# Macaron block: two sets of TensorE transposes done by block transfers and VectorE, with a reordered schedule

**Profile.** One profiled execution on the slowest core, in us unless ns is written; L12 is line 12 of the kernel. 1 busy time (PEld: TensorE's weight loads), 2 busy tenths in 40 slices (PEclk: granted clock), 3 DMA queues, 4 the chain that ended last, 5 costly groups with the idle time before them and its releaser, 6 DMA issues.

```text
span 200.0 us, 2981 instructions
## 1 busy us (share of the span) xinstructions
PE 193.4 (97%) x1033; PEld 163.4 (82%) x1033; DVE 132.8 (66%) x306; ACT 96.1 (48%) x189; POOL 51.5 (26%) x58
## 2 busy tenths in 40 slices
PE   7799999999999999999999979999999999999994
PEld 2698887888888888888998858998888888888894
DVE  3748777997879977688699677593773532355522
ACT  2458463869318762687755666312563201433200
POOL 4259795000469900499000200002000000000000
DMA  5990000062000020000200000000000011000011
GB/s 149 343 337 27 0 0 2 0 243 102 0 0 0 3 52 0 2 2 3 52 0 3 0 2 0 3 0 2 0 0 3 0 52 52 0 3 0 0 52 52
DMA packets 4830, 7.72 MB, mean 39 GB/s; under 512 B 848, under 2 KB 3280, under 8 KB 4560
## 3 DMA queue, kind: packets, MB, share of 16 engines
q1 hardware_dynamic: 4368, 7.15, 10.6%
q10 hardware_dynamic: 448, 0.39, 0.7%
HBM read 5.97 MB, written 1.05 MB: 35 GB/s over the span
## 4 chain that ended last, share of the span: by engine, by line
PE 93%; DVE 3%; DMA 1%; ACT 1%; issue 0%; DVEq 0%; ACTq 0%
PE ring L1000 55%; PE acc L1000 35%; PE acc L1040 2%; DMA residual<-x_in 1%; DVE hidden_T L815 1%; DVE bn L731 1%; PE acc L1158 1%; PE acc L1048 1%; DVE gated L809 0%; ACT hidden_T L576 0%; DVE probs_T L935 0%; DVE mean_var L734 0%; DVE normed_T L839 0%; DVE residual L895 0%; ACT normed_T L618 0%
## 5 line engine op out<-in xcount | busy, mean ns | idle before, releaser
L1000 PE MATMUL ring<-normed_T,w_split 128*128 128x512 f32 (+1 forms) x408 | 90.4, 379 | 0.3 <-DVE normed_T L839 0.3
L1000 PEld LDWEIGHTS ring<-normed_T,w_split 128*128 128x128 f32 x408 | 72.6, 188 | 14.6 <-issue 1.1
L569 ACT ACTIVATE gated<-ring 128x512 f32<-128x512 f32 x40 | 23.8, 597 | 52.3 <-PE ring L1000 50.9
L1000 PE MATMUL acc<-w_split,hidden_T 128*128 128x512 f32 (+1 forms) x247 | 45.4, 334 | 0.0
L809 DVE TENSOR_TENSOR gated<-gated,ring 128x512 f32<-128x512 f32 x34 | 23.3, 686 | 30.5 <-PE ring L1000 30.2
L1000 PEld LDWEIGHTS acc<-w_split,hidden_T 128*128 128x128 f32 x247 | 38.4, 189 | 5.6 <-DVE w_split L929 0.4
L815 DVE TENSOR_TENSOR hidden_T<-gated,hidden_T 128x512 fp32r<-128x512 f32 x32 | 23.2, 726 | 1.8 <-ACT hidden_T L576 1.4
L576 ACT ACTIVATE hidden_T<-gated 128x512 fp32r<-128x512 f32 x32 | 20.1, 628 | 5.9 <-DVE gated L809 5.5
L1000 PE MATMUL ring<-normed_T,expand_split 128*128 128x512 f32 x96 | 22.9, 392 | 0.0
L1000 PEld LDWEIGHTS ring<-normed_T,expand_split 128*128 128x128 f32 x96 | 17.7, 188 | 3.6
L886 DVE TENSOR_TENSOR residual<-residual,acc 128x256 f32<-128x256 f32 x24 | 10.0, 415 | 15.2 <-PE acc L1000 15.1
(11 more groups left out here) (91 smaller groups left out, 192.7 us busy)
## 6 DMA issues: line engine op xcount, KB each, us to landing
raw<-w_in SPq DMA_DIRECT2D x7, 256.0 KB, 3.9
w_raw<-expand_in SPq DMA_DIRECT2D x1, 1152.0 KB, 5.2
w_raw<-w_in SPq DMA_DIRECT2D x1, 1024.0 KB, 7.2
out<-residual SPq DMA_DIRECT2D x8, 128.0 KB, 1.7
residual<-x_in SPq DMA_DIRECT2D x6, 128.0 KB, 6.7
w_raw<-proj_in SPq DMA_DIRECT2D x1, 512.0 KB, 6.1
normed<-normed SPq DMA_DIRECT2D x4, 128.0 KB, 2.2
residual<-x_in ACTq DMA_DIRECT2D x2, 128.0 KB, 2.9
```

The source lines that it names most:

```text
L569: nc.scalar.activation(gated[:, n % GATE_BUFS], ring_bank(s), ACT.Silu if s[0] == "up" else ACT.Gelu).then_inc(act_ready, 1)
L1000: return nc.tensor.matmul(out, stationary, moving, start=start, stop=stop)
```

**Timings so far.**

| what | value |
|---|---|
| time, median of 3 | 201.76 us |
| profiled execution, its own time | 201.78 us |
| its span | 200.0 us |
| TensorE matmul busy | 193.4 us (97%) |
| VectorE busy | 132.8 us (66%) |
| ScalarE busy | 96.1 us (48%) |
| TensorE's share of the chain that ended last | 93% |
| last exponential of batch 0 ends | 81.4 us |
| copy between partitions, issue to landing | 2.2 us |

**Task.**

```
x: (2, 512, 256)
ffn(h)  = fwht(silu(h W1^T) * (h W3^T)) W2^T            # H = 1024
x = x + 0.5 * ffn(layernorm(x))
h = layernorm(layernorm(x)) * gamma + beta              # the attention part normalizes once more
q, k, linear, pre = split(h expand^T)                   # 32, 32, 512, 512
g = linear * gelu(pre); local, value = g[:256], g[256:]
attn = softmax(q k^T / sqrt(32) + position_bias, causal) value
x = layernorm(x) + concat(local, attn) project^T
x = x + 0.5 * ffn(layernorm(x))
```

**Modification.** The order of STEPS is changed in three places: batch 0's probability and value-product steps alternate and come after the first gate chunk of batch 1; that batch's second `loc` chunk comes before the normalized tiles; the output tiles of batch 1 come before the first `up` chunk. Statistics of three output tiles of batch 0 move to later points, and the last normalization of batch 1 is made after `up` chunk 0 instead of 3. Two sets of transposes leave TensorE (`SHUFFLED`): SyncE moves each 32x32 block (runs of 128 bytes, 16 transfers to a set) to its transposed place in `staged`, and one VectorE instruction transposes within all 32x32 blocks. `staged` shares its place in SBUF with `qk_rows` and a new stretch behind it; ScalarE and VectorE then read the transposed tiles from SBUF and not from PSUM.

```diff
--- before.py
+++ after.py
@@ -95,13 +95,13 @@
         loc, val, score, pt, vw = ([tiles(kind, 0, b, n) for b in range(B)] for kind, n in
                                    (("loc", KD), ("val", KD), ("score", NT), ("pt", NT), ("vw", NT)))
         return ([("qk", 0, 0, 0)] + down[:2] + score[0][:2] + down[2:3] + score[0][2:] + down[3:]
-                + loc[0] + t[1] + val[0] + pt[0][:3] + [("qk", 0, 1, 0)] + loc[1][:1] + pt[0][3:] + vw[0]
-                + out[:2] + score[1][:2] + out[2:3] + score[1][2:] + out[3:] + val[1] + pt[1] + t[0][:2] + loc[1][1:]
-                + vw[1][:1] + t[0][2:3] + vw[1][1:2] + t[0][3:] + vw[1][2:])
+                + loc[0] + t[1] + val[0] + [("qk", 0, 1, 0)] + loc[1][:1] + alternate(pt[0], vw[0])
+                + out[:2] + score[1][:2] + out[2:3] + score[1][2:] + out[3:] + val[1] + pt[1] + loc[1][1:] + t[0][:2]
+                + vw[1][:2] + t[0][2:] + vw[1][2:])
 
     def second_ffn():
         up, t = [tiles("up", 1, b, NC) for b in range(B)], tiles("t", 2, 1)
-        return (up[0][:1] + tiles("out", 0, 1) + up[0][1:5] + t[:2] + up[0][5:6] + t[2:] + up[0][6:] + up[1][:1]
+        return (tiles("out", 0, 1) + up[0][:6] + t + up[0][6:] + up[1][:1]
                 + tiles("down", 1, 0) + up[1][1:] + tiles("down", 1, 1))
 
     return first_ffn() + attention() + second_ffn()
@@ -113,6 +113,8 @@
 ATT_SPLITS_AFTER = {("down", 0, 0, 1): (0,), ("down", 0, 0, 2): (1, 2), ("down", 0, 0, 3): (3,),
                     ("up", 0, 1, 4): (4,), ("up", 0, 1, 5): (5,), ("up", 0, 1, 6): (6,)}
 
+STATISTICS_AFTER = {("out", 0, 0, 0): (), ("out", 0, 0, 1): (), ("out", 0, 0, 2): (),
+                    ("score", 0, 1, 1): (("out", 0, 0, 0), ("out", 0, 0, 1)), ("score", 0, 1, 3): (("out", 0, 0, 2),)}
 QK_ROWS_AFTER = {("down", 0, 1, 0): 0, ("vw", 0, 0, 1): 1}
 
 
@@ -125,11 +127,22 @@
 def numbered(kinds):
 
     return {s: n for n, s in enumerate(s for s in STEPS if s[0] in kinds)}
+
+
+SHUFFLED = [("pt", 0, 0), ("t", 2, 1)]
+BLOCK = 32
+BLOCKS = P // BLOCK
+
+
+def shuffled(s):
+
+
+    return s[:3] in SHUFFLED
 
 
 GATES = numbered({"up", "loc", "val"})
 NORMED = numbered({"t"})
-ACCS = numbered({"t", "qk", "had", "down", "score", "pt", "vw", "out"})
+ACCS = {s: n for n, s in enumerate(s for s in STEPS if s not in GATES and not shuffled(s))}
 
 SUMS = numbered({"down", "out"})
 LAST = STEPS[-1]
@@ -225,7 +238,11 @@
         WP = sb("proj_split", [P, EXP // P, 2, D], F32R)
         XT = sb("normed_T", [P, B, 2, KD, S], F32R)
         HID = sb("hidden_T", [P, HIDDEN_SLOTS, 2, S], F32R)
+        with nc.sbuf_tensor("staged_blocks", [P, sum(range(1, NT + 1)), P], F32) as staged:
+            pass
+
         QKS = sb("qk_rows", [P, 2, S], F32R)
+        sb("staged_rest", [P, sum(range(1, NT + 1)) * P - 2 * S])
         gated = sb("gated", [P, GATE_BUFS, S])
         outer = sb("outer_norm", [P, 2, D])
         normed = sb("normed", [P, NT, D])
@@ -278,6 +295,8 @@
         bias_ready, rel_ready, half_ready = sem("bias_ready"), sem("rel_ready"), sem("half_ready")
         warm_ready, table_ready = sem("warm_ready"), sem("table_ready")
         warm_done = sem("warm_done")
+        blocks_moved = [sem(f"blocks_moved{n}") for n in range(len(SHUFFLED))]
+        turned = sem("turned")
         pos_abs, pos_exp, pos_ln, pos_slope = sem("pos_abs"), sem("pos_exp"), sem("pos_ln"), sem("pos_slope")
 
         def logits(b, i):
@@ -324,8 +343,21 @@
 
             return acc_bank(s)[:, D:2 * D]
 
+        def shuffle_tiles(group):
+
+            if group[0] == "pt":
+                return raw[:, 0:sum(range(1, NT + 1)) * P].rearrange("p (m q) -> p m q", q=P)
+            return normed[:, :, :].rearrange("p t (k q) -> p (t k) q", q=P)
+
+        def transposed_probs(s):
+
+            source = logits(*s[2:]) if shuffled(s) else acc_bank(s)[:, 0:(s[3] + 1) * P]
+            return source.rearrange("p (j q) -> p j q", q=P)
+
         def filled(s):
 
+            if shuffled(s):
+                return turned, SHUFFLED.index(s[:3]) + 1
             return (ring_full, ring_end(s)) if s in RING else (acc_full, ACCS[s] + 1)
 
         def hidden(slot, part):
@@ -422,11 +454,31 @@
                 sp.wait_ge(*w2s_piece(n))
             sp.dma_start(att_raw[:, 0:KD * EXPAND_COLS], expand_d).then_inc(expand_in, 16)
             sp.dma_start(att_raw[:, KD * EXPAND_COLS:KD * EXPAND_COLS + EXP // P * D], proj_d).then_inc(proj_in, 16)
+            def shuffle(group):
+
+                n, tiles_in = SHUFFLED.index(group), shuffle_tiles(group)
+                if group[0] == "pt":
+                    sp.wait_ge(exp_ready, SOFT[(*group, NT - 1)] + 1)
+                else:
+                    sp.wait_ge(normed_ready, NORMED[(*group, NT - 1)] + 1)
+                if n:
+                    sp.wait_ge(turned, n)
+                for i in range(BLOCKS):
+                    for j in range(BLOCKS):
+                        r, c = slice(i * BLOCK, (i + 1) * BLOCK), slice(j * BLOCK, (j + 1) * BLOCK)
+                        sp.dma_start(staged[c, 0:tiles_in.shape[1], r], tiles_in[r, :, c])\
+                            .then_inc(blocks_moved[n], 16)
+
             for b in range(B):
+                if b and ("pt", 0, 0) in SHUFFLED:
+                    shuffle(("pt", 0, 0))
                 for which in range(2):
                     have, lack = (slice(h * P // 2, (h + 1) * P // 2) for h in (which, 1 - which))
                     sp.wait_ge(qk_full, 2 * b + which + 1)
                     sp.dma_start(full_rows(which)[lack], full_rows(which)[have]).then_inc(qk_copied[which], 16)
+            for b in range(B):
+                if ("t", 2, b) in SHUFFLED:
+                    shuffle(("t", 2, b))
             for b in range(B):
                 for t in range(NT):
 
@@ -613,7 +665,7 @@
                     src = affine_out(s)
                 else:
                     act.wait_ge(*filled(s))
-                    src = acc_bank(s)[:, 0:D]
+                    src = normed[:, i] if shuffled(s) else acc_bank(s)[:, 0:D]
                 if s[:3] == ("t", 0, 0):
                     nc.scalar.activation(first_normed_T(i, 0), src, ACT.Copy).then_inc(xt_hi, 1)
                     return
@@ -651,7 +703,7 @@
                     if b:
                         act.wait_ge(*filled(("out", 0, 0, i)))
                     nc.scalar.activation(PT[:, 0, 0:i + 1, i * P:(i + 1) * P],
-                                         acc_bank(s)[:, 0:(i + 1) * P].rearrange("p (j q) -> p j q", q=P),
+                                         transposed_probs(s),
                                          ACT.Copy).then_inc(pt_hi, 1)
                 if kind == "vw":
                     act.wait_ge(*filled(s))
@@ -751,7 +803,10 @@
                 n = NORMED[s]
                 if n >= NT:
                     before = next(r for r in NORMED if NORMED[r] == n - NT)
-                    dve.wait_ge(*filled(("t", 0, 0, s[3] | 1) if n < 2 * NT else before))
+                    if shuffled(before):
+                        dve.wait_ge(xt_lo, n - NT + 1)
+                    else:
+                        dve.wait_ge(*filled(("t", 0, 0, s[3] | 1) if n < 2 * NT else before))
 
             def tile_statistics(kind, s):
 
@@ -833,7 +888,7 @@
                 if f == 1:
                     source = affine_out(s)
                 else:
-                    source = acc_bank(s)[:, 0:D]
+                    source = normed[:, i] if shuffled(s) else acc_bank(s)[:, 0:D]
                 dve.wait_ge(xt_hi, n + 1)
                 if s[:3] == ("t", 0, 0):
                     nc.vector.tensor_tensor(first_normed_T(i, 1), source, first_normed_T(i, 0).bitcast(F32),
@@ -901,10 +956,19 @@
                 normalize("ffn0", 0, ("t", 0, 0, t))
             split_first_w13(0)
 
+            def turn(group):
+
+                n, tiles_out = SHUFFLED.index(group), shuffle_tiles(group)
+                dve.wait_ge(blocks_moved[n], 16 * BLOCKS * BLOCKS)
+                nc.vector.transpose(tiles_out.rearrange("p m q -> p (m q)"),
+                                    staged[:, 0:tiles_out.shape[1]].rearrange("p m q -> p (m q)")).then_inc(turned, 1)
+
             pending = None
             shifted = set()
             for n, s in enumerate(STEPS):
                 kind, f, b, i = s
+                if shuffled(s) and i == 0:
+                    turn(s[:3])
                 if pending and not deferred(s):
                     gate_low(pending)
                     pending = None
@@ -932,7 +996,7 @@
                 if kind == "pt":
                     dve.wait_ge(pt_hi, SOFT[s] + 1)
                     high, low = (PT[:, h, 0:i + 1, i * P:(i + 1) * P] for h in range(2))
-                    nc.vector.tensor_tensor(low, acc_bank(s)[:, 0:(i + 1) * P].rearrange("p (j q) -> p j q", q=P),
+                    nc.vector.tensor_tensor(low, transposed_probs(s),
                                             high.bitcast(F32), ALU.subtract).then_inc(pt_lo, 1)
```

(8 more changed lines are left out.)

**Outcome.** The edit hardly moved the run time (+0.36%).

The changed kernel took 202.51 us (median of 6 runs, 202.38 to 202.59) against 201.75 us before (6 runs, 201.67 to 201.91). The ratio is 1.0036, with a 95% interval of 1.0023 to 1.0049: slower by 0.76 us. The profiled execution took 202.49 us and has a span of 200.5 us (before: 201.78 and 200.0).

What follows compares the result with a forecast made beforehand. TensorE was taken as the bound (busy 97% of the span). A 2.1 us slip, with 1.1 and 0.7 us back and about 0.3 us more, was summed to +0.1 to +0.5 us: 202.0 us, range 199.6 to 204.8.

Steps and rivals of the forecast that it cites:

- VectorE would be late and the third output tile with it: Crowded batch 0 stretch: first finished residual near 105.7 instead of 103.56, so the third output tile slips by 2.1 us.
- the six terms: VectorE work after the gate product at 97.8: turning 1.4, splits 1.9 and 1.5, gate remainder 0.6, rows 1.3, sum 0.9.
- that slip: Third output tile of batch 0, started at 103.61 before: 2.1 us later, although its ten transposes are gone.
- The pauses before the normalized tiles of batch 0: TensorE pauses of 0.62 and 0.50 us, closed by the second gate chunk's new place: 1.1 us back.
- the second set of transposes: Eight transposes of batch 1's last normalization leave TensorE: 0.7 us back, with its block transfers expected in time.
- The sum: Slip of 2.1 us, 1.1 and 0.7 us back, about 0.3 us left or lost: +0.1 to +0.5 us.
- the 0.3: Two further transposes ahead of the outputs and short bank waits "leave about 0.3 us more".
- The transfers in time: Each set of 16 block transfers: about 9 us to issue, 2.2 us to land, 11 us, both sets in time.
- The other side: Faster by over 0.2%, chance 0.37; strongest way: VectorE catches up, 2.7 us kept less a few tenths, 199.5 us.

**Why the prediction was right.**

The forecast was 202.0 us (199.6 to 204.8), 0.24 us over the kernel before, with a chance of 0.47 for slower and 0.37 for faster. Measured were 202.51 us and, in a second comparison, 202.25 us, 0.76 and 0.48 us over the kernel before. The way the time would move, and the wait that moves it, were named rightly; two terms of the sum were wrong, and they nearly cancel.

**The main cause.** The change takes about 1.6 us of transposes off TensorE and pays for them with two VectorE instructions ("turning": the transposition within all 32x32 blocks of a set), one of which lies in the tightest stretch of the kernel. VectorE turned the probability blocks (1.51 us, at 97.88) behind a gate product, ahead of a dense run of splits (the making of the low operand parts) that ends in the first finished residual of batch 0; TensorE's third output tile needs that tile's bank. With that one instruction moved into the 1.64 us in which VectorE sat idle before the gate product, and all else as changed, the kernel took 200.74 us, 1.1 us under the kernel before, and the stretch between the value chunks of the two batches shrank by 1.64 us. With it given twice the stretch grew by 1.55 us.

**VectorE would be late and the third output tile with it.** The prediction added up turning 1.4, splits of probabilities 1.9, splits of the value products 1.5, gate remainder 0.6, query and key rows 1.3 and residual sum 0.9, and got 105.7 us for the first finished residual. It came at 105.88, the third tile at 105.94 instead of 103.61. Right, and for the reason given, though the closeness is in part luck: the run of work began at 97.88, about 0.5 us earlier than it would have behind a gate product at the old place (97.77), since six transposes no longer stood ahead of it; and it took 8.00 us where the six terms add up to 7.6, because VectorE waited 0.38 and 0.23 us for ScalarE, which the prediction had left out.

**How much of that slip reaches the end.** The prediction let the tile's 2.1 us stand in full. It was 2.15 us, measured from the start of batch 0's value chunks, and by the end of the output tiles of batch 0 it was 1.60 us. The trace shows where 0.4 us of this returned: the last two logit products of batch 1 held TensorE for 0.82 us before (105.52 to 106.34) and 0.41 us after (107.83 to 108.24). The moved tile statistics fit this, since VectorE now makes the first logits ahead of them; that was not tested alone.

**The pauses before the normalized tiles of batch 0.** In the kernel before TensorE had waited there, 0.62 and 0.50 us. The prediction counted 1.1 us back, and 0.3 us lost again to two more transposes and short waits. The two old pauses did vanish, a new one of 0.50 us came ahead of the last tile, among the value products, where the new order has two of these tiles together. From batch 1's value chunks to the last part's first `down` tile the new order alone gave 1.22 us. The pauses explain most of it. Start to start, ten and four transposes took 3.00 us before (114.08 to 117.08) and took 1.00 and 0.36 apart after, so the old pauses cost 1.64 us and not the 1.12 us that the profile calls idle; the new one costs 0.85 us (121.56 to 122.77 for four transposes). Another 0.3 to 0.4 us comes from a pause of the kernel before that its matmul rows do not mark as idle: six matmuls took from 121.74 to 122.86, 1.12 us where the six behind them took 0.82, and the next weight load waited 0.35 us for VectorE's split of a normalized tile. In the new order that place has no such wait.

**The step that was mis-sized: the second set of transposes.** It was booked as 0.7 us gained. It gave nothing that can be told: with the new order and only this set off TensorE the kernel took 201.04 us, with the order alone 201.15 us, and the same stretch lasted 45.78 and 45.80 us. The eight transposes (0.79 us) came back as a pause of 0.76 us, because the turning (1.24 us), a wait of 0.54 us for ScalarE and the four splits behind them held up the next gate product until TensorE had no free bank. The prediction looked at this place only for late transfers and did not ask whether VectorE could spare the time.

**The sum.** Taken as written, 2.1 less 1.1, less 0.7, plus 0.3, comes to +0.6 us, and not to the +0.1 to +0.5 us that the prediction gives; only if the 0.3 is what remains does it fit. In the profiled executions 1.60 us were lost between the starts of the two batches' value chunks and 1.29 us gained from there to the last part's first `down` tile, +0.31 us together. That this is close to the forecast +0.24 us is luck: the second set that gave nothing (0.7 us too hopeful) and the slip that shrank by itself (0.5 us too dark) nearly cancel. About 0.2 us more was lost outside the span, which no term of the sum has: the time exceeds the span by 1.92 to 2.01 us in every run with both sets off TensorE, and by 1.68 to 1.81 us in every other whose span was recorded. The cause of that is open.

**The transfers in time.** It forecast 11 us for a set; it took 12.0 us (10.0 to the start of the last issue, 2.0 to land) and was in time, by 4.3 us for the first set and 1.0 us for the second. Right, with a small margin for the second.

**The other side.** The prediction's way to a faster kernel was that VectorE catches up, as the tile statistics leave the crowded stretch. It did not in this kernel. But the reordering, which it charged with the deferred splits, is by itself a gain: 201.15 us, ratio 0.9968 (0.9957 to 0.9979). It costs 0.62 us in the crowded stretch, where TensorE waited 0.49 and 0.33 us for VectorE's splits, and gives 1.22 us behind it. So the exchange of the transposes turned a gain of 0.65 us into a loss of 0.5 to 0.8 us. The probabilities alone, turned in the late place, cost 0.98 us over the order alone (202.13 against 201.15); with both sets exchanged and the probabilities turned in the idle time, the kernel was 0.41 us under the order alone (200.74 against 201.15).

Open: whether the exchange would pay with the old order was not tried, nor a place for the second turning that leaves the gate products on their beat.

**What to carry to other kernels.**

Work taken off the busiest engine pays when the engine that takes it over has slack in that very stretch, and can cost more than it saves when it has none: VectorE was 67% busy over the span, yet 1.5 us put in at the wrong place cost 1.6 us, against the same instruction in an idle gap some 2.5 us earlier. When engines walk one list in order, look up the first idle time after the operands have landed and put the new instruction there. Before booking a gain of less than 1 us, follow the taking engine's next product to the bank that the busiest engine waits for.

**What the runs showed that was not expected.**

Small transfers between partitions were cheap. In the window 81 to 95 us the queue moved 5376 packets with 28.8% of the 16 engines' time, 12 ns each (0.288 x 14 us x 16 / 5376); the set was bound by its 16 issues of 0.66 us, with the engines a third busy. The Trainium skill, page "DMA: Bandwidth & Descriptors", section "Why small descriptors are slow (HBM only)", says that SBUF to SBUF transfers do not suffer the penalty of small packets. This trace agrees only roughly: the set moved 0.66 MB in 64.5 us of engine time, 10.2 KB per us, and the query and key copies of the same kernel, in runs of 2048 bytes, 0.26 MB in 18.2 us (28.4% of 16 engines for 4 us), 14.3 KB per us. A byte in 128-byte runs took 1.4 times the engine time.

Turning 32x32 blocks in float32 took 1.51 us for 1280 columns and 1.24 us for 1024, 0.15 to 0.16 us for each 128x128 tile. TensorE needed 0.09 to 0.10 us a tile. The Trainium skill, page "VectorE: DVE Perf Modes", section "The three transpose paths", says that VectorE transposes within 32x32 blocks only, and has it at 311 ns against TensorE's 390 ns for one 128x128 bf16 tile; here, with many float32 tiles in a row, TensorE was the faster.

A wait of TensorE costs more than the profile's idle time: 0.76 us start to start for 0.53 us called idle. And in the kernel that turned twice, the granted clock fell after TensorE had sat idle for 2.87 us, up to 102.94; from 100 to 103 us it was still 1.00. The windows of that kernel (stretch, length, busy us of PE, PEld, DVE, ACT and POOL, granted clock, DMA share, GB/s):

```profile
103.00:105.00 2.00, 2.00 (x10) 2.00 (x11) 2.00 (x5) 2.00 (x6) 0.00 (x0) 0.53 0.00 0
105.00:107.00 2.00, 2.00 (x13) 2.00 (x13) 1.96 (x6) 1.47 (x2) 0.00 (x0) 0.61 0.00 0
```

For most of 103 to 107 us it was at its lower level (1.2 GHz), and six matmuls took 1.50 us instead of 0.98. It cost nothing there, as TensorE was ahead of VectorE: the third tile started at 107.51, right after the residual at 107.45. The changed kernel's pauses in this stretch, of 1.33 us at most, left the clock at 1.00.
